# Expert stage of a mixture-of-experts layer in steps of two tiles

## The edit

The expert stage handles two consecutive tiles in each step, 72 steps in place of 144. The copy of the transposed tiles, the places, the product with the sigmoid and both evictions by ScalarE are one instruction for both tiles. What takes a scalar of the expert (expert copy, sigmoid, clips, last product) stays one instruction for each tile, as do loads, matmuls and scatters; their semaphores are signalled once for each pair. Loads, weights, results and places have rings of eight pairs, the clipped and gated values of four. The distances change too.

```diff
+HELD = 4
+ETWOS = ETILES // 2
...
 def load_xe(n, s):
     after(sp, ue_ready, n - RING + 1)
-    sp.dma_start(xe[s], xs_d[bass.ds(tile_row(n), 128), :]).then_inc(xe_in[s], 16)
+    for k in range(2):
+        sp.dma_start(xe[s][:, k], xs_d[bass.ds(tile_row(n, k), 128), :]).then_inc(xe_in[s], 16)
...
 def scatter(n, s):
     alone(pool, ye_ready, n + 1)
-    pool.indirect_dma_start(
+    for k in range(2):
+        pool.indirect_dma_start(
...
 def fetch(n, s):
+    for k in range(2):
...
-    act.activation(mine[s], table[:, bass.ds(c, TW)], ACT.Copy).then_inc(mine_ready, 1)
+        o = act.activation(mine[s][:, k], table[:, bass.ds(c, TW)], ACT.Copy)
+    o.then_inc(mine_ready, 1)
...
-    act.activation(teT[s % 2][0:IH, :], bank(4 + s % 2)[0:IH, 0:128], ACT.Copy).then_inc(tet_sb, 1)
+    act.activation(teT[s % 2][0:IH, :], bank(4 + s % 2)[0:IH, 0:256], ACT.Copy).then_inc(tet_sb, 1)
...
-    act.activation(ye[s], bank(6 + s % 2)[:, 0:D], ACT.Copy).then_inc(ye_ready, 1)
+    act.activation(ye[s], bank(6 + s % 2)[:, 0:256].rearrange("p (k c) -> p k c", k=2), ACT.Copy).then_inc(ye_ready, 1)
...
-staged(act, ETILES, [(y_copy, 8), (fetch, 0), (sigmoids, 3), (tet_copy, 6)], RING)
+staged(act, ETWOS, [(y_copy, 7), (fetch, 1), (sigmoids, 4), (tet_copy, 6)], RING)
...
-staged(pe, ETILES, [(yt, 8), (tet, 6), (he, 2), (xet, 0)], RING)
+staged(pe, ETWOS, [(yt, 7), (tet, 6), (he, 2), (xet, 0)], RING)
...
 def xet_copy(n, s):
     dve.wait_ge(xet_ps, n + 1)
-    dve.tensor_copy(xeT[s % 2], bank(s % 2)[:, 0:128]).then_inc(xet_sb, 1)
+    dve.tensor_copy(xeT[s % 2], bank(s % 2)[:, 0:256]).then_inc(xet_sb, 1)
 def clip_e(n, s):
...
-        dve.wait_ge(ye_out[s], (n - s) * 2)
-    dve.tensor_tensor(place[s].bitcast(I32), xe[s][:, D:XW], cols(w("place"), n, 1), ALU.max)
+        dve.wait_ge(ye_out[s], (n - s) * 4)
+    dve.tensor_tensor(place[s].bitcast(I32), xe[s][:, :, D], cols(w("place"), n, 2), ALU.max)
...
 def gate_e(n, s):
-    dve.tensor_tensor(ee[s], ge[s], ee[s], ALU.mult).then_inc(m_ready, 1)
+    dve.tensor_tensor(ee[s % HELD], ge[s % HELD], ee[s % HELD], ALU.mult).then_inc(m_ready, 1)
...
-staged(dve, ETILES, [(clip_e, 2), (xet_copy, 0), (gate_e, 4)], RING)
+staged(dve, ETWOS, [(clip_e, 3), (xet_copy, 1), (gate_e, 5)], RING)
```

More of the change, by code:

```diff
@@ L293, in build @@
         taken[0] = 4 * TILES * XW
[L294 to L297, removed]
+        mine = [v.rearrange("p (k c) -> p k c", k=2) for v in [in_bdt(2 * TW) for _ in range(4)] +
+                [t[:, u * 2 * TW:(u + 1) * 2 * TW] for t in Kb for u in range(2)]]
+        xeT = [in_bdt(256) for _ in range(2)]
+        teT = [in_bdt(256) for _ in range(2)]
+        te = [in_bdt(2 * IH).rearrange("p (k c) -> p k c", k=2) for _ in range(2)]
         cnt = in_bdt(8)
@@ L313, in in_qr @@
             return bdt[:, taken[0] - cols:taken[0]]
[L315 to L318, removed]
+        xe = [in_qr(2 * XW).rearrange("p (k c) -> p k c", k=2) for _ in range(RING)]
+        ye = [in_qr(2 * D).rearrange("p (k c) -> p k c", k=2) for _ in range(RING)]
+        place = [in_qr(2) for _ in range(RING)]
+        ge, ee = ([t[:, u * 2 * IH:(u + 1) * 2 * IH].rearrange("p (k c) -> p k c", k=2) for u in range(HELD)] for t in BD)
+        ue = [in_qr(2 * IH).rearrange("p (k c) -> p k c", k=2) for _ in range(HELD)]
         gk = [[bdt[:, (k * 4 + u) * CC:(k * 4 + u + 1) * CC] for u in range(4)] for k in range(2)]
@@ L462, in _, with tile_row @@
                 sp.wait_ge(q, 16 * 2 * TOKT // 4)
-            def tile_row(n):
+            def tile_row(n, k):
                 i = rowi.bitcast(I32)
-                i = i[0:1, n:n + 1] if isinstance(n, int) else i[0:1, bass.ds(n, 1)]
+                i = i[0:1, 2 * n + k:2 * n + k + 1] if isinstance(n, int) else i[0:1, bass.ds(2 * n + k, 1)]
                 return sp.value_load(i, min_val=0, max_val=DUMMY)
@@ L470, in load_xe @@
                 after(sp, ue_ready, n - RING + 1)
-                sp.dma_start(xe[s], xs_d[bass.ds(tile_row(n), 128), :]).then_inc(xe_in[s], 16)
-            staged(sp, ETILES, [(load_xe, 0)], RING)
+                for k in range(2):
+                    sp.dma_start(xe[s][:, k], xs_d[bass.ds(tile_row(n, k), 128), :]).then_inc(xe_in[s], 16)
+            staged(sp, ETWOS, [(load_xe, 0)], RING)
             for q in ye_out:
-                sp.wait_ge(q, 16 * ETILES // RING)
+                sp.wait_ge(q, 2 * 16 * ETWOS // RING)
             def load_y(n, s):
@@ L570, in scatter @@
                 alone(pool, ye_ready, n + 1)
-                pool.indirect_dma_start(
-                    out=ys_d, out_offset=bass.IndirectOffsetOnAxis(ap=place[s].bitcast(I32), axis=0),
-                    in_=ye[s], in_offset=None).then_inc(ye_out[s], 16)
-            staged(pool, ETILES, [(scatter, 0)], RING)
+                for k in range(2):
+                    pool.indirect_dma_start(
+                        out=ys_d, out_offset=bass.IndirectOffsetOnAxis(ap=place[s].bitcast(I32)[:, k:k + 1], axis=0),
+                        in_=ye[s][:, k], in_offset=None).then_inc(ye_out[s], 16)
+            staged(pool, ETWOS, [(scatter, 0)], RING)
             def add_first(n, s):
@@ L693, in fetch @@
             def fetch(n, s):
-                i = rowe.bitcast(I32)
-                i = i[0:1, n:n + 1] if isinstance(n, int) else i[0:1, bass.ds(n, 1)]
-                c = act.value_load(i, min_val=0, max_val=(E - 1) * TW)
-                act.activation(mine[s], table[:, bass.ds(c, TW)], ACT.Copy).then_inc(mine_ready, 1)
+                for k in range(2):
+                    i = rowe.bitcast(I32)
+                    i = i[0:1, 2 * n + k:2 * n + k + 1] if isinstance(n, int) else i[0:1, bass.ds(2 * n + k, 1)]
+                    c = act.value_load(i, min_val=0, max_val=(E - 1) * TW)
+                    o = act.activation(mine[s][:, k], table[:, bass.ds(c, TW)], ACT.Copy)
+                o.then_inc(mine_ready, 1)
             def sigmoids(n, s):
                 act.wait_ge(ge_ready, n + 1)
-                act.activation(ee[s], ge[s], ACT.Sigmoid, scale=mine[s][:, TPAR + 5:TPAR + 6]).then_inc(ee_ready, 1)
+                for k in range(2):
+                    i = act.activation(ee[s % HELD][:, k], ge[s % HELD][:, k], ACT.Sigmoid, scale=mine[s][:, k, TPAR + 5:TPAR + 6])
+                i.then_inc(ee_ready, 1)
             def tet_copy(n, s):
                 act.wait_ge(tet_ps, n + 1)
-                act.activation(teT[s % 2][0:IH, :], bank(4 + s % 2)[0:IH, 0:128], ACT.Copy).then_inc(tet_sb, 1)
+                act.activation(teT[s % 2][0:IH, :], bank(4 + s % 2)[0:IH, 0:256], ACT.Copy).then_inc(tet_sb, 1)
             def y_copy(n, s):
@@ L709, in y_copy @@
                 if not isinstance(n, int) or n >= RING:
-                    act.wait_ge(ye_out[s], (n - s) * 2)
-                act.activation(ye[s], bank(6 + s % 2)[:, 0:D], ACT.Copy).then_inc(ye_ready, 1)
+                    act.wait_ge(ye_out[s], (n - s) * 4)
+                act.activation(ye[s], bank(6 + s % 2)[:, 0:256].rearrange("p (k c) -> p k c", k=2), ACT.Copy).then_inc(ye_ready, 1)
             act.wait_ge(pv_ps, CHUNKS)
@@ L900, in xet @@
             def xet(n, s):
-                pe.wait_ge(xe_in[s], landed(n, s, RING))
-                pe.transpose(bank(s % 2)[:, 0:128], xe[s][:, 0:D], ident).then_inc(xet_ps, 1)
+                pe.wait_ge(xe_in[s], (n - s) * (32 // RING) + 32)
+                for k in range(2):
+                    i = pe.transpose(bank(s % 2)[:, k * 128:(k + 1) * 128], xe[s][:, k, 0:D], ident)
+                i.then_inc(xet_ps, 1)
             def he(n, s):
@@ L907, in he @@
                 after(pe, ue_ready, n - 1)
-                o = bank(2 + s % 2)[:, 0:2 * IH]
-                pe.matmul(o, onesb[0:3, :], mine[s].bitcast(BF16)[0:3, 2 * TB1:], start=True, stop=False)
-                pe.matmul(o, xeT[s % 2], mine[s][:, TW1:TW2], start=False, stop=True).then_inc(he_ps, 1)
+                for k in range(2):
+                    o = bank(2 + s % 2)[:, k * 2 * IH:(k + 1) * 2 * IH]
+                    pe.matmul(o, onesb[0:3, :], mine[s][:, k].bitcast(BF16)[0:3, 2 * TB1:], start=True, stop=False)
+                    i = pe.matmul(o, xeT[s % 2][:, k * 128:(k + 1) * 128], mine[s][:, k, TW1:TW2], start=False, stop=True)
+                i.then_inc(he_ps, 1)
             def tet(n, s):
                 pe.wait_ge(te_ready, n + 1)
-                pe.transpose(bank(4 + s % 2)[0:IH, 0:128], te[s % 2], ident).then_inc(tet_ps, 1)
+                for k in range(2):
+                    i = pe.transpose(bank(4 + s % 2)[0:IH, k * 128:(k + 1) * 128], te[s % 2][:, k], ident)
+                i.then_inc(tet_ps, 1)
             def yt(n, s):
@@ L918, in yt @@
                 after(pe, ye_ready, n - 1)
-                pe.matmul(bank(6 + s % 2)[:, 0:D], teT[s % 2][0:IH + 1, :], mine[s][0:IH + 1, TW2:TPAR],
-                          start=True, stop=True).then_inc(ye_ps, 1)
-            staged(pe, ETILES, [(yt, 8), (tet, 6), (he, 2), (xet, 0)], RING)
```

(26 more changed lines are left out.)

## What the kernel has to compute

```python
w, idx = jax.lax.top_k(gate_probs, K)                  # K = 2 of E = 16
...
he = jnp.einsum('nd,edh->enh', xf, expert_w1) + expert_b1[:, None, :]
a = expert_act
te = swiglu5(he, a[:, 0, None, None], a[:, 1, None, None], ...)
oe = jnp.einsum('enh,ehd->end', te, expert_w2) + expert_b2[:, None, :]
y = jnp.einsum('ne,end->nd', cw, oe)
...
def swiglu5(h, alpha, gate_scale, up_shift, gate_clamp_raw, up_clamp_raw):
    g = jnp.clip(h[..., ::2], -gate_clamp, gate_clamp)
    u = jnp.clip(h[..., 1::2], -up_clamp, up_clamp)
    return g * jax.nn.sigmoid(g * alpha) * gate_scale * (u + up_shift)
```

## Baseline

| what | value |
|---|---|
| median of 3 runs | 766.28 us (759.38 to 770.41) |
| profiled execution | 760.76 us, span 759.0 us |
| PE, DVE, ACT, POOL busy | 75%, 74%, 64%, 60% of the span |
| first transpose copy of the expert stage (L1235) | 479.3 us |
| last one | 700.3 us |

### Profiler output for the unedited kernel

The page is one execution under the profiler, slowest core; times in us unless marked ns, Lnnn a source line. Parts: engine busy times, 40 slices in busy tenths (PEclk is TensorE's granted clock), DMA queues, the critical chain, the costliest instruction groups (busy, mean ns, idle before and its releaser), DMA issues.

```text
span 759.0 us, 15745 instructions
## 1 busy us (share of the span) xinstructions
PE 570.4 (75%) x3588; PEld 425.2 (56%) x3588; DVE 558.5 (74%) x2102; ACT 482.0 (64%) x1113; POOL 453.6 (60%) x487
## 2 busy tenths in 40 slices
PE   1877366688888998898888772799999999989100
PEld 1655234567677667767767551466666666656100
DVE  6677402467888887888897865587999999969276
ACT  1468656777877767777634312476878778758353
POOL 5478702233588876887786775054666666556454
PEclk9999777799999989999977855587999999969655
DMA  3133202222333322323331335222333333322498
GB/s 95 44 96 98 70 29 84 71 75 81 106 103 100 99 71 98 109 85 107 107 102 41 108 111 99 50 81 70 91 91 93 92 91 91 87 66 73 140 316 237
DMA packets 90635, 73.20 MB, mean 96 GB/s; under 512 B 9689, under 2 KB 77657, under 8 KB 90457
## 3 DMA queue, kind: packets, MB, share of 16 engines
q1 hardware_dynamic: 72281, 49.98, 22.9%
q0 software_dynamic: 8704, 17.91, 7.0%
q10 hardware_dynamic: 9600, 4.72, 2.4%
HBM read 36.50 MB, written 36.07 MB: 96 GB/s over the span
## 4 chain that ended last, share of the span: by engine, by line
PE 40%; DVE 17%; issue 11%; POOL 10%; ACT 10%; DMA 8%; SPq 2%; DVEq 1%; ACTq 1%; POOLq 0%
PE ps L825 7%; PE ps L812 6%; PE ps L910 5%; PE ps L851 5%; DVE bdt L1244 3%; POOL bdt L521 3%; DMA bdt<-ys_d 3%; POOL bdt L529 3%; POOL xs_d L562 2%; PE ps L914 2%; ACT QVP L658 2%; PE ps L809 2%; DVE bdt L1235 2%; DVE bdt L1251 2%; PE ps L909 2%
## 5 line engine op out<-in xcount | busy, mean ns | idle before, releaser
L571 POOL DMA_INDIRECT ys_d<-bdt x144 | 140.0, 972 | 101.7 <-issue 54.2
L562 POOL DMA_INDIRECT xs_d<-bdt,small x128 | 140.3, 1096 | 55.1 <-issue 34.2
L697 ACT ACTIVATE bdt<-QVP 128x424 f32 x144 | 80.2, 557 | 49.7 <-issue 48.5
L627 ACT ACTIVATE bdt<-ps 128x512 f32<-128x512 f32 x64 | 67.2, 1054 | 52.8 <-PE ps L812 51.9
L910 PE MATMUL ps<-bdt 128*128 128x192 f32 x288 | 94.5, 413 | 0.0
L812 PEld LDWEIGHTS ps<-Kb,QVP 128*128 128x128 f32 x512 | 76.7, 214 | 4.3 <-issue 0.4
L812 PE MATMUL ps<-Kb,QVP 128*128 128x128 f32 x512 | 75.8, 297 | 0.0
L539 POOL TENSOR_TENSOR SS<-SS,small 128x512 f32<-128x512 f32 x32 | 32.8, 1047 | 53.3 <-DVE small L1062 53.3
L825 PEld LDWEIGHTS ps<-QVP 128*64 128x64 f32 x1024 | 60.5, 143 | 5.0 <-issue 5.0
L825 PE MATMUL ps<-QVP 128*64 128x32 f32 x1024 | 62.3, 228 | 0.0
L1058 DVE TENSOR_TENSOR SS<-bdt,BD 128x1024 f32<-128x1024 f32 x16 | 31.7, 1982 | 39.0 <-DMA BD<-bd_d 35.8
(11 more groups left out here) (202 smaller groups left out, 1384.4 us busy)
## 6 DMA issues: line engine op xcount, KB each, us to landing
bdt<-xs_d SPq DMA_DIRECT2D x144, 64.5 KB, 1.9
bd_d<-bdt SPq DMA_DIRECT2D x16, 528.0 KB, 2.9
BD<-bd_d SPq DMA_DIRECT2D x32, 256.0 KB
bdt<-ys_d SPq DMA_DIRECT2D x32, 256.0 KB, 4.2
res_d<-bdt SPq DMA_DIRECT2D x32, 128.0 KB, 2.2
res<-res_d SPq DMA_DIRECT2D x16, 256.0 KB, 8.1
out<-bdt ACTq DMA_DIRECT2D x16, 256.0 KB, 4.2
ys_d<-bdt POOLq DMA_INDIRECT x144
```

The source lines that it names most:

```text
L562: pool.indirect_dma_start(out=xs_d, out_offset=bass.IndirectOffsetOnAxis(ap=sl32[s].bitcast(I32)[:, k * TILES + t:k * TILES + t + 1], axis=0),
L571: pool.indirect_dma_start(out=ys_d, out_offset=bass.IndirectOffsetOnAxis(ap=place[s].bitcast(I32), axis=0), in_=ye[s], in_offset=None).the ...
L627: act.activation(o[:, 4 * u:4 * u + 4], bank(1 + u % 2).rearrange("p (b y j) -> p b y j", b=4, j=SEG), ACT.Copy).then_inc(ar_sb, 1)
L697: act.activation(mine[s], table[:, bass.ds(c, TW)], ACT.Copy).then_inc(mine_ready, 1)
```

## Forecast, written ahead of the run

No engine alone bounded the kernel before; after the change POOL would set the floor, near 1.3 us a tile. From 766 us: minus 11 (steady work), minus 10 (stops), plus 4 (fill and drain), about 749 us, between 734 and 765.

## Measured

The edit cost 8.9% of the run time.

The changed kernel takes 832.87 us (832.72 to 833.77, median of 4 runs) against 764.85 us before: ratio 1.0891, 95% interval 1.081 to 1.0973. It is 68 us slower. A ratio compares the faster executions of either kernel alone, while a median is over all of them, so a ratio can differ from the quotient of two medians.

A forecast was written before the change was run, and what follows sets the result against it.

The forecast's parts named there:

- The steady step: Expert stage at full clock: 1.43 us a tile falls to about 1.33, saving 11 us over some 115 tiles.
- The clock: Slower case: POOL or register loads keep today's pace, longer fill keeps TensorE's clock low; 770 us, slower by over 2% 0.07.
- The two stops: Expert stage: clips waiting 4.4 and 2.5 us for scatters to land; wider slack covers both, counted as 10 us saved.
- Filling and draining: Expert stage's start and end: seven pair steps instead of eight tile steps, costing some 4 us.

## Review

### Why the prediction was wrong

The prediction was 749 us, between 734 and 765 us, with 7% for slower by over 2%; the kernel took 832.87 us, ratio 1.0891 to the kernel before.

**Main cause.** The change set the last matmul and the copy of its result one step earlier, from distance 8 to 7, one step behind ScalarE's copy of the second transpose instead of two. That copy is ScalarE's last work in a step and the copy of the result its first, so TensorE's last matmul and ScalarE's whole step alternate: 3.61 us for a pair at full clock, where two tiles took 2.86. With these two distances put back at 8 and all else of the change kept, the kernel took 744.99 us, 0.981 of the kernel before (0.968 to 0.994). With them set to 7 in the kernel before, without any pair, it took 908.56 us. With 7 kept and ScalarE's second-transpose copy moved ahead of its expert copies and sigmoids, it took 744.48 us.

**The steady step: the step that failed.** The prediction added up each engine's instructions, found GpSimd's 1.3 us a tile to be the floor and expected 1.33. It never followed a tile around the new distances, and so had no term for two engines that take turns. In the changed kernel a tile takes 2.0 us: 20 scatters in 40 us. With the two distances back at 8, 1.27 us a tile were measured, GpSimd's 0.96 us and 0.31 us of issue, so the count of instructions was sound, and the merged copy on VectorE took 0.41 us for two where two took 0.56.

**The clock.** For a slower kernel the prediction named GpSimd or the register loads at the old pace and a low clock from a longer fill, and gave it 770 us. It came from the pauses instead. While the changed kernel ran at 1.2 GHz, TensorE had no pause for 16.5 us; the clock rose, a step became 3.6 us with about 1 us of idle TensorE in it, and the clock fell again. The Trainium skill, page "TensorE: Matmul & The Clock Gate", section "A second HAM failure mode: psum-queue depth-cycling", tells of short idle times between groups of matmuls that make the clock go up and down; this trace agrees, with windows at 0.50 and at 1.00 in turn and 0.59 to 0.67 as the mean of 40 us. What the clock costs beside the ring was measured with four more transposes in each pause: the clock stayed at 1.00 and the kernel took 809.62 us, 23 us less than the changed kernel by the medians. From first to last scatter this is 256.1 against 275.8 us in the profiles, 20 us. The intervals of the two ratios to the kernel before overlap (1.048 to 1.092, and 1.081 to 1.097), so this part is about 20 us and not better known. The ring at full clock is the rest: 809.62 us against 744.99 us with distance 8, 65 us, or 256.1 against 183.7 us from first to last scatter, 72 us.

**The two stops: right.** The wider ring of slots was to take away the two stops of 4.4 and 2.5 us in which VectorE waited for a scatter to land. In the changed kernel VectorE's first instruction of a pair waits 103.1 us for matmuls and never for a scatter; with distance 8 it waits 0.4 us for one, and each 40 us from 500 to 660 us hold 31 to 33 scatters. The gain was there, and the ring hid it.

**Filling and draining: too small.** It was put at 4 us, for seven steps of a pair in place of eight of a tile. At the prediction's own paces, 2.66 us a pair and 1.43 us a tile, these are 18.6 and 11.4 us, 7 us apart. In the changed kernel the first scatter starts 18.4 us behind the first transpose copy, where it was 11.5 us before; with distance 8, one step more, it is 21.4 us. The rest of the stage was better than predicted: from first to last scatter the kernel with distance 8 took 183.7 us in its profile, and the kernel before 219.1 us. That is 35 us less, where the prediction had 21 us for the pace and the stops together. So it is partly luck that the kernel without the ring, at 745 us, comes close to the 749 us predicted: misses of both signs are in it.

### What to carry to other kernels

In a schedule by steps, write down for every hand-over between two engines its distance and the places of both functions in their engines' steps. Where work goes from the end of one engine's step to another engine and is awaited at the start of the first engine's next step, the two take turns, though each has idle time; one more step of distance, or the hand-over placed early in the step, freed them here. Do this before adding up busy times, since those said 1.33 us a tile where the ring gave 1.8 us at full clock.

### What the runs showed of the hardware

- With TensorE idle for about 1 us in each step of 3.6 us, the clock fell from 2.4 to 1.2 GHz; it rose after 16.5 us without a pause, and fell again. With transposes in the pause, TensorE idle for about 0.7 us ahead of the last matmul in a step of 3.66 us, the clock stayed at 1.00 from 540 to 740 us.
- In steps of one tile with distance 7 the clock did not come back: it was 0.50 in every 40 us from 500 to 860 us, with matmuls recorded for 37.5 of 40 us and a pause of about 0.2 us in each step. The slow clock lengthens the ring there: its last matmul takes 0.80 us, against 0.39 us at full clock.
- A register load ahead of ScalarE's expert copy cost 0.35 us in the changed kernel, where ScalarE had just waited for the matmul. With distance 8, where it had work queued, 0.1 to 0.27 us lay between the copy of the result and the expert copy.
